# Eight-block transformer on eight cores: more zero products, another order in the latent attention, the attention's end by key tiles

## The chip, the cores and the metric

One Trainium2 chip, eight cores. Each core runs the same program on its own batch element (256 tokens of 128 features); the cores never exchange data. The metric is the device time of the slowest core in microseconds (us), as a median of runs. The three runs of the kernel before lie within 0.9%.

## The reference, cut to what matters

`x` is [8, 256, 128] and passes eight blocks, each `x = x + tanh(gate) * block(layernorm(x))`: an mLSTM cell, a mixture of experts, an attention over a context, a mixture, a multi-query attention, a latent attention with a mixture behind it, an attention over the context, a mixture. All four attentions compute, per head of 4 or 8 features,

```python
scores = einsum('bhqd,bhkd->bhqk', q, k) * scale
attn = softmax(scores, axis=-1)
out = einsum('bhqk,bhkd->bqhd', attn, v)
```

The latent attention takes its queries, keys and values from the same tokens:

```python
Q = (hs @ q_w + q_b).reshape(B, S, H, HD).transpose(0, 2, 1, 3)
K = (hs @ k_w + k_b).reshape(B, S, H, KPH).transpose(0, 2, 1, 3)
V = (hs @ v_w + v_b).reshape(B, S, H, KPH).transpose(0, 2, 1, 3)
scores = jnp.einsum('bhsk,bhtk->bhst', Q[..., :KPH], K) / math.sqrt(KPH)
```

## The kernel before

The program is a list of eight **stages** (0 to 7), one for each block. Each stage gives every engine a straight list of instructions, and each engine works through the lists of all stages in the order in which they are written; semaphores are all that holds one engine for another. So the order of the work is the order of the code. SP issues the loads; a weight piece waits for a free slot in a ring of four, which POOL or DVE frees when it has made the low halves.

A stage begins with the layer norm: DVE computes statistics (L75, L76), ACT the root (L92), DVE `xn` (L82), PE turns it (L116), ACT copies it to `xnT` (L128). **Zero products** stand between the real ones: `warm_up` (L99) issues so many products of a 128x128 by a 128x512 matrix in f16 into a PSUM bank whose contents are not used. Their counts are the tables `WARM` (ahead of the turn of stage i), `WARM_TURNED` (behind it) and `WARM_OUT` (around an output projection). Both operands are `NM`, which holds zeros at first and a few columns of negative maxima later.

An **attention** has 16 heads in four groups of four, 256 queries and 256 keys in two tiles of 128. PE projects the queries of a group (L1152); DVE packs them in f16 parts (`Qs`). For each head PE computes scores with the queries on the partitions (`max_scores`, L1183, banks 0 and 1 in turn) and DVE takes their maxima (L1372). POOL (for group 3 DVE, L1398 and L1399) makes the shifts `NM` of the maxima, PE turns them (`turn`, L1195), DVE adds them to the queries (`shift_q`, L1406). PE then computes the scores again, turned, with the shift (`scores_T`, L1208, banks 2 to 5), in two units a group; ACT takes the exponential of a unit of 1024 columns at once (L1335); PE weighs the values with it (`weigh`, L1222, 16 instructions a group, 8 for each key tile); ACT copies the result out (L1347); PE turns it to tokens (`turn_out`, L1232, into banks 2 and 3); and DVE divides by the sums (L1429, L1430). Since banks 2 and 3 are needed by the scores, the first two groups are turned only behind the seventh of eight exponentials, ahead of the last weighing.

In stages 2, 4 and 6 a product over the scores uses all 128 rows of the array. In **stage 5**, the latent attention, the keys of a head lie in 32 rows, so L1183 and L1208 use 32 rows each, and each group has two projections, queries (L1152) and keys (L1155), and two packs (L1357, L1359). Its fourth projection stands behind the first scores of group 0; its values (L1170, with a bias product of one row, L1171) behind the scores of heads 2 and 3.

In stage 4, **the choice** picks a context token for each query: DVE finds the largest score (L1489 to L1496), PE turns the one-hot rows (L1457), ACT copies them, PE picks keys and values (L1461, L1466), ACT and DVE place the keys.

POOL also makes the low halves of the next mixture's weights in quarters of a piece (L177), in stage 2 three behind each group's shifts.

## Time and profile before

| | us |
|---|---|
| runs | 260.68, 261.93, 262.85 (median 261.93) |
| the profiled execution's own time | 262.15 |
| its span on the slowest core, core 0 | 260.1 |
| spans of the eight cores | 260.1, 258.7, 256.6, 254.8, 256.5, 256.9, 259.0, 257.5 |
| mean granted TensorE clock, cores 0 to 7 | 0.914, 0.918, 0.933, 0.940, 0.933, 0.924, 0.920, 0.933 |
| busy on core 0: PE, DVE, ACT, POOL | 226.8, 173.4, 161.6, 52.0 |

A row of the timeline merges several like instructions; the number in brackets at its end is the idle time of the engine before it, and what ended it.

### The profile page before, as it was taken

The page shows a single profiled execution, that of the slowest core. Times are in us where ns is not written, and L with a number is a line of the kernel's source. Part 1 is how long each engine was busy: PE and PEld are TensorE (multiplying, and loading weights), DVE is VectorE, ACT ScalarE, POOL GpSimd, SP SyncE. Part 2 cuts the span into 40 slices and gives each one's busy share as a digit, 9 for nine tenths or more (in the row PEclk, how much of TensorE's full clock was granted, in tenths as well). Part 3 has the DMA queues.
Part 4 walks back from the last instruction along what each step waited for, and adds up shares of the span by engine and source line. Part 5 has one row for each costly group of instructions (what it writes and reads, how often), then busy time and mean ns, then how long its engine had stood idle before and what let it go on. Part 6 is the DMA issues. An engine that isn't in the chain of part 4 may idle for free.

```text
span 260.1 us, 4672 instructions; the slowest of 8 cores (254.8 to 260.1 us)
## 1 busy us (share of the span) xinstructions
PE 226.8 (87%) x1665; PEld 153.8 (59%) x1665; DVE 173.4 (67%) x518; ACT 161.6 (62%) x308; POOL 52.0 (20%) x103
## 2 busy tenths in 40 slices
PE   6779999995999999999984899888898799799973
PEld 2369689992454589999852444453233686354462
DVE  4546976899793778888886881357721627792696
ACT  3667698963566886769736377262674854666640
POOL 7000214440193015456800110001000000010000
PEclk9975899999799999999997799886557999999999
DMA  6999517970025002963000000000000000000000
GB/s 124 289 346 326 191 27 181 318 249 1 0 82 164 0 3 82 277 221 93 0 0 0 3 0 3 24 18 0 3 0 0 3 1 0 0 3 4 0 0 20
DMA packets 6574, 19.86 MB, mean 76 GB/s; under 512 B 1044, under 2 KB 3220, under 8 KB 6040
## 3 DMA queue, kind: packets, MB, share of 16 engines
q1 hardware_dynamic: 6552, 19.57, 25.1%
q8 instruction: 13, 0.21, 0.3%
q14 instruction: 9, 0.07, 0.1%
HBM read 18.91 MB, written 0.13 MB: 73 GB/s over the span
## 4 chain that ended last, share of the span: by engine, by line
PE 58%; DVE 28%; ACT 6%; issue 4%; DMA 2%; SPq 1%; DVEq 0%; ACTq 0%
PE ps L559 13%; DVE small L1372 8%; PE ps L816 7%; PE ps L1222 7%; PE ps L603 6%; DVE x L897 4%; PE ps L1208 4%; PE ps L1183 4%; PE ps L1152 3%; PE ps L104 2%; PE ps L1232 2%; DMA consts<-in_consts 2%; DVE xn L82 2%; DVE P L885 2%; PE ps L288 1%
## 5 line engine op out<-in xcount | busy, mean ns | idle before, releaser
L1372 DVE TENSOR_REDUCE small<-ps 128x2 f32<-128x512 f32 x64 | 41.5, 688 | 5.3 <-PE ps L1183 5.2
L1335 ACT ACTIVATE P<-ps 128x1024 f32<-128x1024 f32 x32 | 32.0, 1023 | 18.4 <-PE ps L1208 18.1
L816 PE MATMUL ps<-w_down,P 128*128 128x128 f32 x244 | 32.6, 278 | 4.3 <-DVE x L897 2.5
L559 PE MATMUL ps<-x_hi,w_hi 128*128 128x256 f16 x129 | 35.2, 273 | 0.3
L897 DVE SCALAR_TENSOR_TENSOR x<-ps,G,x 128x128 f32<-128x128 f32 x96 | 29.2, 346 | 9.0 <-PE ps L816 7.9
L559 PE MATMUL ps<-x_lo,w_hi 128*128 128x256 f16 x129 | 35.2, 273 | 0.0
L559 PE MATMUL ps<-x_hi,w_lo 128*128 128x256 f16 x129 | 35.2, 273 | 0.0
L816 PEld LDWEIGHTS ps<-w_down,P 128*128 128x128 f32 x244 | 29.5, 192 | 6.3 <-issue 5.8
L177 POOL TENSOR_TENSOR w_lo<-ring,w_hi 128x256 f16<-128x256 f32 (+2 forms) x22 | 27.3, 1260 | 28.5 <-ACT ring L168 28.5
L104 PE MATMUL ps<-NM 128*128 128x512 f16 x100 | 28.2, 412 | 3.0 <-POOL NM L1771 1.8
L1387 POOL TENSOR_TENSOR NM<-small,shift_down 128x8 f16<-128x8 f32 x12 | 2.8, 231 | 109.2 <-DVE small L1372 109.0
L1183 PE MATMUL ps<-KZ,Qs 128*128 128x256 f16 x96 | 19.0, 297 | 4.0 <-DVE KZ L1363 1.4
L166 ACT ACTIVATE w_hi<-ring 128x1024 f16<-128x1024 f32 (+3 forms) x27 | 19.3, 715 | 1.2 <-DMA ring<-in_l0f_up 1.2
L885 DVE SCALAR_TENSOR_TENSOR P<-ps,PL 128x512 f32<-128x512 f32 (+1 forms) x23 | 15.6, 680 | 5.8 <-ACT PL L864 4.4
L864 ACT ACTIVATE PL<-ps 128x512 f32<-128x512 f32 (+1 forms) x23 | 13.3, 585 | 9.9 <-PE ps L559 9.7
L104 PEld LDWEIGHTS ps<-NM 128*128 128x128 f16 x100 | 10.7, 110 | 12.2 <-POOL NM L1771 1.8
L603 PE MATMUL ps<-w_down,P 128*128 128x128 f32 x128 | 15.5, 276 | 0.0
L1429 DVE RECIPROCAL small<-ps 128x32 f32<-128x32 f32 x4 | 1.4, 358 | 20.7 <-PE ps L1232 20.7
L1183 PEld LDWEIGHTS ps<-KZ,Qs 128*128 128x128 f16 x96 | 7.5, 102 | 13.1 <-issue 4.9
L1208 PE MATMUL ps<-Qaug,KZ 128*128 128x256 f16 x96 | 14.0, 273 | 1.2 <-DVE Qaug L1406 1.2
L603 PEld LDWEIGHTS ps<-w_down,P 128*128 128x128 f32 x128 | 14.8, 192 | 0.2
L168 ACT ACTIVATE ring<-ring 128x256 f32<-128x256 f32 (+2 forms) x22 | 14.9, 677 | 0.0
(284 smaller groups left out, 416.4 us busy)
## 6 DMA issues: line engine op xcount, KB each, us to landing
ring<-in_l1f_up SPq DMA_DIRECT2D x9, 512.0 KB, 4.7
w_down<-in_l1f_dn SPq DMA_DIRECT2D x1, 2304.0 KB, 18.7
ring<-in_l0f_up SPq DMA_DIRECT2D x4, 512.0 KB, 10.5
w_down<-in_l0f_dn SPq DMA_DIRECT2D x1, 2048.0 KB, 19.5
l0f_aux<-in_l0f_aux SPq DMA_DIRECT2D x1, 1108.0 KB, 14.0
w_down<-in_l2f_dn SPq DMA_DIRECT2D x1, 1024.0 KB, 7.6
ring<-in_l2f_up SPq DMA_DIRECT2D x2, 512.0 KB, 7.0
w_l2m<-in_l2m SPq DMA_DIRECT2D x1, 724.5 KB, 9.5
```

Of the source, the lines that this page charges most:

```text
L104: nc.tensor.matmul(k.ps[:, bank, :], k.shift_zeros[:, 0:P], k.shift_zeros[:, :], start=True, stop=True)
L166: ins = nc.scalar.activation(self.k.w_hi[:, at + a:at + b], piece, ACT.Copy, scale=W_SCALE)
L177: ins = nc.gpsimd.tensor_tensor(self.k.w_lo[:, at + a:at + b], self.k.ring[:, p % RING, a:b], self.k.w_hi[:, at + a:at + b], ALU.subtract)
L559: ins = nc.tensor.matmul(out, w[:, at:at + P], x[:, :], start=(n == 0), stop=(n == 2))
L603: ins = nc.tensor.matmul(down(e)[:, t, :], H[e % R][:, b, t * P:(t + 1) * P], w2, start=(b == 0), stop=(b == NF - 1))
L816: ins = nc.tensor.matmul(y[:, n * N + t * P:n * N + (t + 1) * P], h[:, i * N + t * P:i * N + (t + 1) * P], k.dn[self.tag][:, blk * P:(blk ...
L885: nc.vector.scalar_tensor_tensor(self.raw[u % self.RAW][:, 0:n], k.ps[:, self.banks(u)[-1][0], 0:n], 1.0 / W_SCALE, self.sg[u % 2][:, 0:n] ...
L897: ins = nc.vector.scalar_tensor_tensor(k.x[:, t, :], self.y(u)[:, n * N + t * P:n * N + (t + 1) * P], gate, k.x[:, t, :], ALU.mult, ALU.add)
L1183: ins = nc.tensor.matmul(k.ps[:, j % 2, t * N:(t + 1) * N], k.Qs[self.rows(j), g, t * P:(t + 1) * P], self.head_keys(g, j), start=True, st ...
L1208: ins = nc.tensor.matmul(k.ps[:, 2 + j, t * N:(t + 1) * N], self.head_keys(g, j)[:, t * P:(t + 1) * P], k.Qaug[self.rows(j), g % 2, :], st ...
L1335: nc.scalar.activation(k.P32[:, u % 4, :], s, ACT.Exp, scale=self.scale).then_inc(self.s_ex, 1)
L1372: nc.vector.tensor_reduce(self.mx[:, g % 2, :, j], k.ps[:, j % 2, :].rearrange("p (t n) -> p t n", t=T), X_AXIS, ALU.max).then_inc(self.s_ ...
```

## The change

1. **Zero products.** They read a buffer of their own, `zeros`, and no longer `NM`. Their number grows by 48: 10 in stage 0 (`WARM_MIX`), 6 ahead of stage 2's turn, 15 in the choice (`WARM_CHOICE`), 1 in each output projection of stages 4 and 5, 4 ahead of stage 5's turn, 6 in the latent attention (`WARM_OWN`, two in each of groups 0 to 2), 5 behind stage 5's output projection (`WARM_LATENT`).
2. **The latent attention.** Its fourth projection and its values go ahead of the scores of heads 2 and 3, the values into bank 6; ACT's fourth pair of copies goes ahead of all exponentials.
3. **The end of each attention.** The last exponential is two of 512 columns, one for each key tile, and the last weighing starts behind the first of them. Outputs are turned into banks 0 and 1: group 0's behind the turn of the last shifts, group 1's ahead of the last weighing. One key projection of stage 3 goes to bank 2.
4. **Weight quarters.** In stage 2 the last three quarters on POOL wait for DVE's shifts of group 3.

```diff
-WARM = (0, 8, 9, 8, 7, 2, 8, 12)
+WARM = (0, 8, 15, 8, 7, 6, 8, 12)
-WARM_OUT = (4, 1)
+WARM_OUT = (4, 2)
+WARM_LATENT = 5
+WARM_CHOICE = (5, 4, 6)
+WARM_MIX = (4, 3, 3)
+WARM_OWN = 2
...
-        for r in (0, 1, 3):
+        for r in (0, 1):
             mask(r)
+        warm_up(nc, k, WARM_MIX[0], 7)
         pe.wait_ge(s_a, 1)
         mask(2)
         turn(0, a_)
+        warm_up(nc, k, WARM_MIX[1], 7)
+        mask(3)
...
         turn(1, em)
+        pe.wait_ge(s_d, 1)
+        warm_up(nc, k, WARM_MIX[2], 4)
...
-        self.O = k.ps[:, 2:4, :].rearrange("p t (h e) -> p t h e", h=NHEAD)
+        self.O = k.ps[:, 0:2, :].rearrange("p t (h e) -> p t h e", h=NHEAD)
...
         self.max_scores(pe, 0, (0, 1))
         if self.keys == "ctx":
             self.proj(pe, 2)
+        if self.own:
+            self.proj(pe, 3)
+            self.own_values(pe)
         self.max_scores(pe, 0, (2, 3))
-        if self.own:
-            self.own_values(pe)
-        else:
+        if not self.own:
             self.add_hi(pe, 2)
             self.proj(pe, 3)
...
         for g in range(GROUPS):
             self.turn(pe, g)
+            if g == GROUPS - 1:
+                self.turn_out(pe, 0)
             if g + 1 < GROUPS:
                 self.max_scores(pe, g + 1, (2, 3))
+            if self.own and g + 1 < GROUPS:
+                if g:
+                    pe.wait_ge(self.s_ex, self.b_ex + 2 * g - 1)
+                warm_up(nc, k, WARM_OWN, 2)
             self.scores_T(pe, 2 * g)
-            if self.own and g == 0:
-                self.proj(pe, 3)
...
         self.weigh(pe, GROUPS - 2)
-        pe.wait_ge(self.s_ex, self.b_ex + self.UNITS - 1)
-        for g in range(GROUPS - 2):
-            self.turn_out(pe, g)
-        self.weigh(pe, GROUPS - 1)
+        self.turn_out(pe, 1)
+        for t in range(T):
+            self.weigh(pe, GROUPS - 1, (t,))
...
+            if u < self.UNITS - 1:
+                nc.scalar.activation(k.P32[:, u % 4, :], s, ACT.Exp, scale=self.scale).then_inc(self.s_ex, 1)
+            else:
+                probs = k.P32[:, u % 4, :].rearrange("p (j s q) -> p j s q", j=2, s=T)
+                for t in range(T):
+                    nc.scalar.activation(probs[:, :, t, :], k.ps[:, 4:6, t * N:(t + 1) * N], ACT.Exp,
+                                         scale=self.scale).then_inc(self.s_ex, 1)
-            if self.own and u == 1:
-                self.proj_hi(act, 3)
...
+        warm_up(nc, k, WARM_CHOICE[0], 6)
         pe.wait_ge(self.s_oh, 1)
...
+        warm_up(nc, k, WARM_CHOICE[1], 2)
         pe.wait_ge(self.s_ohT, 1)
...
+        warm_up(nc, k, WARM_CHOICE[2], 2)
         pe.wait_ge(self.s_chosen, 1)
...
+                if g == GROUPS - 1:
+                    pool.wait_ge(a.s_nm, a.b_nm + GROUPS)
                 for i in range(3 * g, 3 * g + 3):
                     k.loads.make_lo(nc, pool, pieces[i // 4], i % 4, 4)
...
         nc.tensor.matmul(k.ps[:, 1, 0:N], lat.w_out[0:rows, :], k.attnT[0:rows, :], start=True, stop=True).then_inc(lat.s_o, 1)
+        warm_up(nc, k, WARM_LATENT)
         g.tensor(pe)
...
-        k.shift_zeros = k.NM[:, :, :, :].rearrange("p r t n -> p (r t n)")
+        k.shift_zeros = sb("zeros", [P, 4 * P], F16)[:, :]
...
-        late = [ContextKeys(nc, k, att[3], part, (1, 1, 0)[part]) for part in range(3)]
+        late = [ContextKeys(nc, k, att[3], part, (2, 1, 0)[part]) for part in range(3)]
```

In the latent attention PE stood before like this behind its first three projections (`PL` holds its keys, `w_l2m` its weights; what a row waits for is in brackets):

```order
L1183 MATMUL ps<-PL,Qs 128x256 [waits att_packed]
L1183 MATMUL ps<-PL,Qs 128x256 x3
L1183 MATMUL ps<-PL,Qs 128x256 [waits att_maxima,att_packed]
L1183 MATMUL ps<-PL,Qs 128x256
L1183 MATMUL ps<-PL,Qs 128x256 [waits att_maxima]
L1183 MATMUL ps<-PL,Qs 128x256
L1170 MATMUL ps<-w_l2m,xnT 128x64 [waits att_packed]
L1171 MATMUL ps<-w_l2m,ones 128x64
L1170 MATMUL ps<-w_l2m,xnT 128x64
L1171 MATMUL ps<-w_l2m,ones 128x64
```

And now (L1190 is the old L1183, L1160 and L1163 the fourth projection, L1177 and L1178 the values):

```order
L1190 MATMUL ps<-PL,Qs 128x256 [waits att_packed]
L1190 MATMUL ps<-PL,Qs 128x256 x3
L1160 MATMUL ps<-xnT,w_l2m 128x256 [waits att_packed]
L1163 MATMUL ps<-xnT,w_l2m 128x256
L1177 MATMUL ps<-w_l2m,xnT 128x64
L1178 MATMUL ps<-w_l2m,ones 128x64
L1177 MATMUL ps<-w_l2m,xnT 128x64
L1178 MATMUL ps<-w_l2m,ones 128x64
L1190 MATMUL ps<-PL,Qs 128x256 [waits att_maxima,att_packed]
L1190 MATMUL ps<-PL,Qs 128x256
```

The fourth projection and the values now stand ahead of the scores of heads 2 and 3, for which DVE's next maxima wait. Further down on PE, from the turn of group 0's shifts on, stood before:

```order
L1195 MATMUL ps<-identh,NM 128x128 [waits att_shifts]
L1195 MATMUL ps<-identh,NM 128x128
L1183 MATMUL ps<-PL,Qs 128x256 [waits att_maxima,att_packed]
L1183 MATMUL ps<-PL,Qs 128x256
L1183 MATMUL ps<-PL,Qs 128x256 [waits att_maxima]
L1183 MATMUL ps<-PL,Qs 128x256
L1208 MATMUL ps<-Qaug,PL 128x256 [waits att_q_shifted]
L1208 MATMUL ps<-Qaug,PL 128x256 x3
L1152 MATMUL ps<-xnT,w_l2m 128x256 [waits l2m_values_copied,att_packed]
L1155 MATMUL ps<-xnT,w_l2m 128x256
```

And now:

```order
L1204 MATMUL ps<-identh,NM 128x128 [waits l2m_values_copied,att_shifts]
L1204 MATMUL ps<-identh,NM 128x128
L1190 MATMUL ps<-PL,Qs 128x256 [waits att_maxima,att_packed]
L1190 MATMUL ps<-PL,Qs 128x256
L1190 MATMUL ps<-PL,Qs 128x256 [waits att_maxima]
L1190 MATMUL ps<-PL,Qs 128x256
L108 MATMUL ps<-zeros 128x512 x2
L1217 MATMUL ps<-Qaug,PL 128x256 [waits att_q_shifted]
L1217 MATMUL ps<-Qaug,PL 128x256 x3
```

Two zero products stand ahead of the first turned scores, and the projection behind them is gone. At the end of every attention (here stage 2) ACT had before, from the fifth exponential on:

```order
L1335 ACTIVATE P<-ps 128x1024 [waits att_weighed,att_scores_T] x2
L1347 ACTIVATE PL<-ps 128x256 [waits att_weighed]
L1335 ACTIVATE P<-ps 128x1024 [waits att_weighed,att_scores_T] x2
L1347 ACTIVATE PL<-ps 128x256 [waits att_weighed] x2
L1342 ACT_TABLE_LOAD
```

And now (L1348 and L1352 are exponentials, L1363 copies of weighed values):

```order
L1348 ACTIVATE P<-ps 128x1024 [waits att_weighed,att_scores_T] x2
L1363 ACTIVATE PL<-ps 128x256 [waits att_weighed]
L1348 ACTIVATE P<-ps 128x1024 [waits att_weighed,att_scores_T]
L1352 ACTIVATE P<-ps 128x2x256 [waits att_weighed,att_scores_T]
L1352 ACTIVATE P<-ps 128x2x256
L1363 ACTIVATE PL<-ps 128x256 [waits att_weighed] x2
```

The eighth exponential has become two of half its columns; PE's last weighing waits for them one after the other.

## Rows read from the trace of the kernel before

**Rows 1.** The page's first line: span of the slowest core, and of all eight.

```profile
span 260.1 us, 4672 instructions; the slowest of 8 cores (254.8 to 260.1 us)
```

**Rows 2.** Stretches of core 0: length, busy us of each engine (instructions), PEclk, DMA share, GB/s.

```profile
21.00:27.00 6.00, 6.00 (x24) 5.43 (x24) 4.43 (x13) 3.99 (x9) 0.00 (x0) 0.50 0.93 314
90.00:126.00 36.00, 35.95 (x327) 33.42 (x327) 29.33 (x87) 28.49 (x39) 17.38 (x9) 1.00 0.41 122
141.00:146.00 5.00, 3.20 (x13) 1.70 (x13) 4.26 (x8) 0.80 (x3) 0.18 (x2) 0.50 0.00 0
167.50:170.50 3.00, 3.00 (x8) 1.99 (x9) 0.00 (x0) 0.35 (x2) 0.00 (x0) 0.50 0.11 27
178.00:198.00 20.00, 18.46 (x133) 6.11 (x131) 8.84 (x18) 10.57 (x15) 1.19 (x6) 0.50 0.00 1
```

**Rows 3.** Timeline of core 0, stage 2: start, length, instruction, count, idle time before.

```profile
61.50 0.61 DVE L715 SCALAR_TENSOR_TENSOR x<-PH,small,x 128x128 f32<-128x128 f32 x2
...
63.62 0.78 PE L116 MATMUL ps<-early,xn 128*128 128x128 f32 x2 [1.56 <-DVE xn L82]
...
86.44 0.48 DVE L1522 SCALAR_TENSOR_TENSOR x<-attn,tanh_g,x 128x256 f32<-128x256 f32 x1
```

**Rows 4.** Timeline of core 3, the same two ends of stages.

```profile
59.11 0.61 DVE L715 SCALAR_TENSOR_TENSOR x<-PH,small,x 128x128 f32<-128x128 f32 x2
...
83.32 0.48 DVE L1522 SCALAR_TENSOR_TENSOR x<-attn,tanh_g,x 128x256 f32<-128x256 f32 x1
```

**Rows 5.** Timeline of core 0, stage 4.

```profile
138.77 0.40 PE L1457 MATMUL ps<-identh,P 128*128 128x128 f16 x4 [1.03 <-DVE P L1496]
...
140.22 0.61 PE L1461 MATMUL ps<-P,Kc 128*128 128x256 f16 x2 [1.05 <-ACT P L1474]
...
142.37 1.01 PE L1183 MATMUL ps<-KZ,Qs 128*128 128x256 f16 x4 [1.35 <-DVE KZ L1363]
...
142.99 1.29 DVE L1372 TENSOR_REDUCE small<-ps 128x2 f32<-128x512 f32 x2 [0.25 <-PE ps L1183]
...
147.68 0.28 DVE L1406 TENSOR_TENSOR Qaug<-ps,Qs 128x256 f16<-128x256 f16 x1
```

**Rows 6.** Timeline of core 0, stage 5.

```profile
166.93 0.93 PE L116 MATMUL ps<-early,xn 128*128 128x128 f32 x2 [0.76 <-DVE xn L82]
...
171.57 0.48 DVE L1357 SCALAR_TENSOR_TENSOR Qs<-ps,w_l2m,hi 128x256 f16<-128x256 f32 x1 [4.24 <-ACT hi L1300]
...
174.59 0.43 PE L1170 MATMUL ps<-w_l2m,xnT 128*128 128x64 f32 x2
...
181.62 1.29 DVE L1372 TENSOR_REDUCE small<-ps 128x2 f32<-128x512 f32 x2 [1.86 <-PE ps L1183]
...
198.89 0.29 DVE L1430 TENSOR_TENSOR attn<-ps,small 128x128 f32<-128x128 f32 x1
...
201.80 0.61 PE L479 MATMUL ps<-w_l2m,xnT 128*128 128x8 f32 x4 [0.99 <-ACT xnT L1602]
```

**Rows 7.** Timeline of core 0, stage 6.

```profile
222.97 0.94 DVE L1357 SCALAR_TENSOR_TENSOR Qs<-ps,w_l3x,hi 128x256 f16<-128x256 f32 x2 [2.15 <-ACT hi L1296]
...
223.94 3.83 DVE L1372 TENSOR_REDUCE small<-ps 128x2 f32<-128x512 f32 x6
...
227.69 0.28 DVE L1406 TENSOR_TENSOR Qaug<-ps,Qs 128x256 f16<-128x256 f16 x1
...
237.63 1.94 ACT L1335 ACTIVATE P<-ps 128x1024 f32<-128x1024 f32 x2 [0.48 <-PE ps L1208]
...
239.62 1.07 PE L1222 MATMUL ps<-P,V 128*32 128x256 f32 x16
...
241.47 2.75 PE L104 MATMUL ps<-NM 128*128 128x512 f16 x12
...
242.06 0.42 DVE L1430 TENSOR_TENSOR attn<-ps,small 128x256 f32<-128x256 f32 x1
```

**Rows 8.** The page's costliest groups: busy us, mean ns of one, idle time before.

```profile
L864 ACT ACTIVATE PL<-ps 128x512 f32<-128x512 f32 (+1 forms) x23 | 13.3, 585 | 9.9 <-PE ps L559 9.7
```

More of the change, by code:

```diff
@@ L1087 @@
     UNITS = 2 * GROUPS
+    EXPS = UNITS + 1
     def __init__(self, nc, k, n, tag, ln, kd, dv, scale, w, K, V, in_sem, keys, bias=None, bias_v=None, done=None):
@@ L1101, in __init__ @@
         self.b_mx = self.b_rd = NHEAD * n
-        self.b_st = self.b_ex = self.UNITS * n
+        self.b_st, self.b_ex = self.UNITS * n, self.EXPS * n
         if bias is not None:
@@ L1149, in proj @@
             pe.wait_ge(self.s_prep, self.b_prep + 1)
-            if self.own:
-                pe.wait_ge(self.s_vc, 1)
         ins = nc.tensor.matmul(self.q_psum(g), self.w["q"][:, g * P:(g + 1) * P], k.xnT[:, :], start=True,
@@ L1166, in own_values @@
         nc, k, nv = self.nc, self.k, NHEAD * self.dv
-        pe.wait_ge(self.s_prep, self.b_prep + 1)
         for t in range(T):
-            out = k.ps[:, 7, t * P:t * P + nv]
+            out = k.ps[:, 6, t * P:t * P + nv]
             nc.tensor.matmul(out, k.xnT[:, t * P:(t + 1) * P], self.w["v"][:, 0:nv], start=True, stop=False)
@@ L1191, in turn @@
             pe.wait_ge(self.s_qa, self.b_qa + g)
+        if g == 0 and self.own:
+            pe.wait_ge(self.s_vc, 1)
         if g == 3:
@@ L1214, in weigh @@
         nc, k = self.nc, self.k
-        pe.wait_ge(self.s_ex, self.b_ex + 2 * g + 2)
+        pe.wait_ge(self.s_ex, self.b_ex + 2 * g + 2 + (1 if g == GROUPS - 1 and T - 1 in parts else 0))
         if g >= 2 and 0 in parts:
@@ L1231, in turn_out @@
         for t in range(T):
-            ins = nc.tensor.transpose(k.ps[:, 2 + t, g * P:(g + 1) * P], self.OS[g][:, t * P:(t + 1) * P], k.ident)
+            ins = nc.tensor.transpose(k.ps[:, t, g * P:(g + 1) * P], self.OS[g][:, t * P:(t + 1) * P], k.ident)
         if g == GROUPS - 1:
@@ L1251, in tensor @@
             self.proj(pe, 2)
+        if self.own:
+            self.proj(pe, 3)
+            self.own_values(pe)
         self.max_scores(pe, 0, (2, 3))
-        if self.own:
-            self.own_values(pe)
-        else:
+        if not self.own:
             self.add_hi(pe, 2)
@@ L1320, in scalar @@
             self.choice_scalar(act)
+        for g in range(2 if self.keys == "ctx" else 3, GROUPS):
+            self.proj_hi(act, g)
         if self.own:
             act.wait_ge(self.s_v, 1)
-            values_copy(nc, k, self, 7).then_inc(self.s_vc, 1)
-        for g in range(2 if self.keys == "ctx" else 3, GROUPS):
-            if not (self.own and g == 3):
-                self.proj_hi(act, g)
+            values_copy(nc, k, self, 6).then_inc(self.s_vc, 1)
         for g in self.summed:
@@ L1334, in scalar @@
             s = k.ps[:, 2 + 2 * hc:4 + 2 * hc, :].rearrange("p a b -> p (a b)")
-            nc.scalar.activation(k.P32[:, u % 4, :], s, ACT.Exp, scale=self.scale).then_inc(self.s_ex, 1)
-            if self.own and u == 1:
-                self.proj_hi(act, 3)
+            if u < self.UNITS - 1:
[5 more added lines that the diff above has]
+                                         scale=self.scale).then_inc(self.s_ex, 1)
             if u in (3, 5):
@@ L1771, in _ @@
                 nc.gpsimd.memset(k.shift_zeros.bitcast(F32), 0.0).then_inc(k.s_fill, 1)
+                nc.gpsimd.memset(k.NM[:, :, :, :].rearrange("p r t n -> p (r t n)").bitcast(F32), 0.0)
                 nc.gpsimd.memset(k.ones[:, :], 1.0)
```

## The prediction

> **What bounds the kernel now.** I read the spans of all cores first, then the table of stretches with the granted clock, then the timeline of the slowest core, stage by stage, beside that of a faster core. The span is 260.1 us on the slowest core and 254.8 on the fastest [rows 1], with the same program on each; the work is the same, so something outside the list of instructions makes the 5 us. The stretches [rows 2] show it: in stage 3 (90 to 126 us) PE is occupied for 35.95 of 36.00 us at a granted clock of 1.00, the level of 2.4 GHz, while the stretches at 21 to 27, 141 to 146, 167.5 to 170.5 and 178 to 198 us are at 0.50, the level of 1.2 GHz, where each product takes twice as long. The reader is to see what PE did ahead of them: it waited for DVE and ACT in the layer norms and in the choice [rows 5], and in stage 5 it had products of 32 rows and of one row. The last stretch is the odd one: PE counts as occupied for 18.46 of 20.00 us, and the clock still stays at 0.50. The Trainium skill ("TensorE: Matmul & The Clock Gate", Part 1) says that the gate follows how busy the PE has been; by that this stretch would be at the full clock, and the trace disagrees. What changes in the sum by it is rival B.
>
> The stages that the change leaves alone (1, 3, 7 and the mixture of stage 5) I cost at nothing. Nearly all of what it may bring is clock, and the second part is the end of each attention.
>
> **The price of one product.** At the full clock 12 zero products take 2.75 us [rows 7], 0.23 each with the last one's tail; at half the clock I take twice that, 0.46.
>
> **Stages 0 and 1.** The ten products of `WARM_MIX` stand where PE waits for DVE's scans, for the mask and for the first weighted scores, so at the full clock (10 x 0.23 = 2.3 us) I cost them at nothing. Core 0, with half clock in 21 to 27, ends stage 1 at 61.50 + 0.61 = 62.11 us [rows 3], core 3 at 59.11 + 0.61 = 59.72 [rows 4]. If the products hold the clock as core 3 had it, core 0 gains 2.4. Ends: 0, and 3.5, as core 3 itself may not be at the full clock throughout. I take **-2.4**, the measured difference.
>
> **Stage 2.** Six more products take 1.4 us and PE idles 1.56 ahead of the turn [rows 3]: hidden. Core 0 takes 86.92 - 62.11 = 24.81 for the stage, core 3 takes 83.80 - 59.72 = 24.08 [rows 3, 4]. **-0.7**, between 0 and -0.7. The weight quarters leave DVE's last shifts alone; POOL's work ends later, but stage 3, which needs the weights, begins only behind 86.9. I take -0.2, between 0 and -0.4.
>
> **Stage 4.** The 15 products stand in three waits of PE, for DVE's one-hot rows, ACT's copy and the placed keys: 1.03, 1.05 and 1.35 us idle [rows 5], against 5, 4 and 6 products of 0.23, so 1.15, 0.92 and 1.38. They fit within 0.1 us if the clock is full when they start. What the half clock costs: from the first maxima to the first shifted queries 147.68 - 142.99 = 4.69 us [rows 5], the same work in stage 6 at the full clock 227.69 - 223.94 = 3.75 [rows 7]. **-0.9**, between 0 and -1.4 (the picks at 140.22 are slow too).
>
> **Stage 5, up to the first pack.** Four more products (0.9 us) fill the 0.76 us that PE idles ahead of the turn [rows 6]. From 167.5 to 170.5 PE is occupied throughout at half the clock [rows 2], with the projections that the first pack waits for; at the full clock these 3 us would take half as long, less the latency that no clock shortens. **-0.9**, between 0 and -1.5.
>
> **Stage 5, from the first pack to the division.** Now 198.89 - 171.57 = 27.3 us [rows 6]. Stage 6 does the same at the full clock in 242.06 - 222.97 = 19.1 [rows 7]. The latent attention has six packs more on DVE (0.48 each [rows 6], 2.9). The fourth projection and the values now stand ahead of the scores of heads 2 and 3: four rows of value products, of at most 0.43 each [rows 6], and the projection, while DVE has a pack and two maxima to do; I charge 0.7. The end is 0.3 shorter, below. At the full clock throughout that makes 19.1 + 2.9 + 0.7 - 0.3 = 22.4, a gain of 4.9. With the half clock throughout the gain is what the moved projection frees (DVE idled 1.86 us behind it [rows 6], and the turned outputs cost less) less six products of 0.46, 2.8: about +0.5, between -0.5 and +1.5. Which of the two? Behind the values PE still has only thin products for some 5 us, until the first zero products; so I expect the clock to fall once more there, as it had by 178 [rows 2]. But then, in groups 1 and 2, the zero products of 128 rows stand beside the weighing, and products without a pause are what PE did in 21 to 27 and 167.5 to 170.5 [rows 2], behind which the clock came back. I take half of the gain, **-2.5**. The five products behind the projection (1.15 us) meet 0.99 us of idle time [rows 6]: nothing at the full clock.
>
> **The ends of the attentions in stages 2, 4 and 6.** The seventh and eighth exponentials take 237.63 to 239.57, and the last weighing starts at 239.62 [rows 7]. Half an exponential is 0.585, from a row of ACT on 512 columns [rows 8]; so the first half ends at 237.63 + 0.97 + 0.585 = 239.19 and the second at 239.77. The weighing's first 8 products could start 0.4 us earlier, and the pair of turned outputs that still stands ahead of it takes some of that. **-0.3** a stage, -0.9 in all, between 0 and -1.2. I charge the turn of group 0 nothing: it lies in the wait for the shifted queries.
>
> **The sum** is -2.4 - 0.7 - 0.2 - 0.9 - 0.9 - 2.5 - 0.9 = -8.5 us. The profiled execution took 262.15 (span 260.1 and 2.05 around it), 0.2 above the median of the runs, 261.93. So 261.9 - 8.5 = **253.4 us**. Own range of this case: 250.5 to 256.
>
> **Rivals.**
> A. The clock stays full in the whole latent attention: 2.4 more, **251.0**. For it: the projections now stand in one piece with the values. Against: the thin stretch is still there. 0.14.
> B. The latent attention stays at half the clock as now, occupied or not: +0.5 instead of -2.5, **256.4**. For it: 18.46 of 20 us occupied did not lift it [rows 2]. Against: six products of full height are new there. 0.20.
> C. The products change no clock and fit their gaps, as they may where the half clock comes from something that core 0 has and core 3 has not: only the ends of attentions and the moved projection are left, -1 to -2, **260.5**. 0.08.
> D. Slower: the products meet the half clock and outgrow their gaps. At 0.46 each the choice overruns by 2.3 - 1.0, 1.8 - 1.1 and 2.8 - 1.4, together 3.4; stage 2 by 15 x 0.46 less 9 x 0.23 and 1.56, 3.3; stage 5 by 1.5 ahead of the turn, 2.8 inside and 1.3 behind. Sum 12.3, less 1.4 for the ends: **272.8**. It decides when the granted clock is at 0.50 where these rows start: one such stage of 3.3 us already outweighs the ends. Against: the zero products in place now (stage 6 and 7, 0.23 each) start at the full clock. 0.04.
> E. A load limit. The clock in dense work is 1.00 [rows 2]. The Trainium skill (same page, Part 1) tells of a peak-current limit, 13/16 of the clock once three cores of a die run dense products, which zero operands do not trip; by that rule more dense work on eight cores would speak against the change. The trace shows no such level. If it came, stage 3's 36 occupied us would grow by 36 x 3/13 = 8.3 us and the other two mixtures by about half of that together, and the kernel would end near **266**. 0.02.
>
> The forecast has 0.52. Which of 48 products hold the clock differs from core to core, and the slowest of eight counts, so both sides of the range are wide: 247.5 (A, with every other term at its better end) to 258.5 (B, with one stage not held). About 1% (2.6 us) is what a measurement of this kernel can tell from no change. Faster: the forecast, A and B, and a little of C: 0.87. Same: most of C, 0.08. Slower: D and E, 0.05.
>
> **What would show it.** PEclk at 1.00 in stages 0, 2 and 4 and at the start of stage 5 on every core; the stretch at 0.50 in stage 5 under 12 us instead of 20; the maxima of group 1 no longer 1.86 us idle; the last weighing as two rows of eight, the first starting 0.3 us behind the middle of the last exponential. I am wrong if the idle time ahead of L1457, L1461 and the scores of stage 4 disappears and the row behind starts later than now, if the latent stretch stays at 0.50 from end to end, or if another core than core 0 loses in stage 1 what core 0 gains in stage 0.

## The result

The changed kernel takes **253.23 us** (median of 4 runs, 252.92 to 254.28), the kernel before, beside it, 261.8: ratio 0.968, 95% interval 0.963 to 0.973. The forecast was 253.4. A second series gave 253.48 us and 0.9711 (0.9672 to 0.9749).

The page's first line answers to [rows 1]:

```profile
span 251.5 us, 4769 instructions; the slowest of 8 cores (249.0 to 251.5 us)
```

**The clock.** Stretches of the changed kernel, first on core 2, the slowest, then on core 4, then on core 0. Columns as in [rows 2], with PEclk third from the end:

```profile
20.00:26.00 6.00, 5.13 (x30) 3.58 (x29) 5.55 (x20) 4.93 (x13) 0.00 (x0) 1.00 0.96 294
62.00:66.00 4.00, 3.08 (x18) 1.77 (x17) 3.12 (x6) 2.53 (x4) 0.00 (x0) 1.00 0.00 0
134.00:143.00 9.00, 7.56 (x54) 3.46 (x52) 6.95 (x15) 3.90 (x9) 0.60 (x3) 1.00 0.00 0
162.00:168.00 6.00, 5.56 (x33) 4.25 (x32) 2.95 (x6) 4.58 (x9) 0.00 (x0) 1.00 0.10 25
169.00:179.40 10.40, 9.22 (x56) 2.40 (x60) 7.56 (x16) 2.99 (x4) 1.79 (x9) 0.50 0.01 2
179.40:186.00 6.60, 6.60 (x44) 1.60 (x40) 3.46 (x8) 3.80 (x5) 0.00 (x0) 0.50 0.00 0
...
170.20:180.30 10.10, 9.26 (x60) 2.39 (x60) 7.17 (x15) 4.35 (x5) 1.18 (x6) 0.50 0.01 2
180.40:186.00 5.60, 5.22 (x70) 1.85 (x68) 1.97 (x5) 4.29 (x7) 0.00 (x0) 1.00 0.00 0
...
27.90:31.20 3.30, 3.00 (x15) 2.11 (x16) 3.02 (x16) 2.22 (x6) 0.00 (x0) 0.50 0.75 259
```

The stretches at 0.50 in stages 0 and 4 and at the fronts of stages 2 and 5 are at 1.00 now, on all eight cores. The long one in stage 5 remains: 10.2 us on six cores, 17.1 us on cores 2 and 7, and these two are the slowest. Cores 0 and 5 have a short one at the start of stage 1, as cores 4 and 7 had it before. In stage 3 (90 to 126 us) the clock is 1.00, as before.

**Stage 5** on core 2, timeline, answering to [rows 6]:

```profile
164.47 0.48 DVE L1373 SCALAR_TENSOR_TENSOR Qs<-ps,w_l2m,hi 128x256 f16<-128x256 f32 x1 [3.15 <-ACT hi L1313]
...
165.72 0.70 PE L1160 MATMUL ps<-xnT,w_l2m 128*128 128x256 f32 x2
...
172.25 1.03 PE L108 MATMUL ps<-zeros 128*128 128x512 f16 x2
...
173.21 0.63 PE L1217 MATMUL ps<-Qaug,PL 32*128 32x256 f16 x8
...
174.28 1.29 DVE L1388 TENSOR_REDUCE small<-ps 128x2 f32<-128x512 f32 x2 [1.24 <-PE ps L1190]
...
179.32 1.29 DVE L1388 TENSOR_REDUCE small<-ps 128x2 f32<-128x512 f32 x2 [1.57 <-PE ps L1190]
...
190.56 0.29 DVE L1446 TENSOR_TENSOR attn<-ps,small 128x128 f32<-128x128 f32 x1
```

From the first pack to the division it is 190.56 - 164.47 = 26.1 us, against 27.3 before. On core 4 it is 24.2 (163.82 to 187.99). A pair of zero products costs 1.03 us here, and the scores stand right behind it. The maxima of groups 2 and 3 still wait, 1.24 and 1.57 us. The first of these waits is the 1.86 us of [rows 6], which the prediction ascribed to group 1 and expected to be gone.

**All stages.** A stage ends with the last row in which DVE writes `x`; stage 5 is cut where its attention is added, ahead of the mixture's results. Lengths in us, means of the eight cores of each profiled execution, in brackets the shortest and longest. Stages 3 and 7 are 45.67 and 14.93 in every run, the mixture of stage 5 is 16.1 to 16.2.

| kernel | median | ratio | 0 | 1 | 2 | 4 | 5, attention | 6 |
|---|---|---|---|---|---|---|---|---|
| before | 261.93 | | 25.05 | 35.73 | 24.62 | 31.84 | 37.20 (36.3 to 38.1) | 24.09 |
| the change | 253.23 | 0.968 | 23.68 | 35.34 | 23.62 | 30.43 | 34.25 (33.7 to 35.8) | 23.80 |
| e1 order alone | 257.63 | 0.985 | 24.70 | 35.65 | 24.29 | 31.54 | 34.49 (34.1 to 34.7) | 23.80 |
| e2 none in latent | 252.94 | 0.969 | 23.59 | 35.22 | 23.61 | 30.43 | 32.96 (32.8 to 33.1) | 23.80 |
| e3 held | 252.16 | 0.966 | 23.51 | 35.37 | 23.61 | 30.43 | 33.20 (32.4 to 34.8) | 23.80 |
| e4 thin rows | 255.21 | 0.977 | 23.39 | 35.53 | 23.62 | 30.43 | 36.38 (35.7 to 36.6) | 23.80 |
| e5 in the waits | 250.12 | 0.956 | 24.00 | 35.35 | 23.61 | 30.43 | 31.49 (31.5 to 31.5) | 23.80 |
| e6 products alone | 256.43 | 0.981 | 23.56 | 35.89 | 24.08 | 30.72 | 35.86 (35.3 to 36.9) | 24.09 |
| e7 exponential whole | 254.52 | 0.974 | 23.46 | 35.21 | 23.91 | 30.72 | 35.09 (34.1 to 36.2) | 24.09 |
| e8 more in stage 1 | 252.58 | 0.966 | 23.39 | 35.29 | 23.61 | 30.43 | 33.15 (32.8 to 34.3) | 23.80 |
| e9 everywhere | 250.32 | 0.958 | 23.60 | 35.04 | 23.61 | 30.43 | 31.49 (31.5 to 31.5) | 23.80 |
| e10 the change again | 253.48 | 0.971 | 23.65 | 35.22 | 23.61 | 30.43 | 33.74 (33.7 to 33.8) | 23.80 |
| e11 projection back | 254.78 | 0.974 | 23.61 | 35.40 | 23.61 | 30.43 | 35.32 (35.0 to 35.7) | 23.80 |
| e12 from the start | 249.76 | 0.955 | 23.45 | 35.04 | 23.61 | 30.43 | 31.62 (31.5 to 32.6) | 23.80 |

The reader is to see how quiet the columns 2, 4 and 6 are: stages 4 and 6 repeat within 0.03 us on all cores of all runs that share their code and clock. So one profiled execution separates terms of 0.2 us there, which the times of whole runs cannot. In stages 0, 1 and 5 it does not, since the clock falls at other places in each execution: the changed kernel itself has 34.25 us in one profile and 33.74 in the other (e10).

### The profile page after: what moved, and what is told of

It is laid out like the page before. It is cut to its first block, busy times and chain, and to the rows that moved or that the text cites. A ratio compares the mean times of both kernels' runs of the same rounds, so it can differ in the third digit from the quotient of the medians.

```text
span 251.5 us, 4769 instructions; the slowest of 8 cores (249.0 to 251.5 us)
## 1 busy us (share of the span) xinstructions
PE 225.8 (90%) x1713; PEld 149.4 (59%) x1713; DVE 172.5 (69%) x518; ACT 161.8 (64%) x312; POOL 52.2 (21%) x104
## 4 chain that ended last, share of the span: by engine, by line
PE 55%; DVE 27%; ACT 9%; issue 5%; DMA 2%; SPq 1%; DVEq 0%; ACTq 0%
PE ps L568 12%; DVE small L1388 9%; PE ps L1231 7%; PE ps L825 7%; PE ps L612 6%; PE ps L1217 5%; PE ps L108 4%; PE ps L1190 4%; DVE x L906 3%; DMA consts<-in_consts 2%; ACT w_hi L170 2%; DVE xn L86 2%; PE ps L1160 2%; DVE P L894 2%; PE ps L1241 1%
## 5 line engine op out<-in xcount | busy, mean ns | idle before, releaser
L108 PE MATMUL ps<-zeros 128*128 128x512 f16 x148 | 40.3, 402 | 3.0 <-POOL zeros L1793 1.8
L1348 ACT ACTIVATE P<-ps 128x1024 f32<-128x1024 f32 x28 | 28.3, 1024 | 21.2 <-PE ps L1217 21.0
L825 PE MATMUL ps<-w_down,P 128*128 128x128 f32 x244 | 32.6, 278 | 4.3 <-DVE x L906 2.5
L181 POOL TENSOR_TENSOR w_lo<-ring,w_hi 128x256 f16<-128x256 f32 (+2 forms) x22 | 27.3, 1260 | 28.0 <-ACT ring L172 26.7
L108 PEld LDWEIGHTS ps<-zeros 128*128 128x128 f16 x148 | 14.6, 105 | 17.1 <-issue 2.8
L1190 PE MATMUL ps<-KZ,Qs 128*128 128x256 f16 x96 | 17.5, 274 | 3.6 <-DVE small L1388 1.1
L568 PEld LDWEIGHTS ps<-x_hi,w_hi 128*128 128x128 f16 x129 | 12.8, 99 | 2.3 <-issue 0.8
L1231 PE MATMUL ps<-P,V 128*32 128x256 f32 x192 | 14.1, 388 | 0.0
```

What stands on the lines that cost most here:

```text
L108: nc.tensor.matmul(k.ps[:, bank, :], k.shift_zeros[:, 0:P], k.shift_zeros[:, :], start=True, stop=True)
L181: ins = nc.gpsimd.tensor_tensor(self.k.w_lo[:, at + a:at + b], self.k.ring[:, p % RING, a:b], self.k.w_hi[:, at + a:at + b], ALU.subtract)
L568: ins = nc.tensor.matmul(out, w[:, at:at + P], x[:, :], start=(n == 0), stop=(n == 2))
L825: ins = nc.tensor.matmul(y[:, n * N + t * P:n * N + (t + 1) * P], h[:, i * N + t * P:i * N + (t + 1) * P], k.dn[self.tag][:, blk * P:(blk ...
L1190: ins = nc.tensor.matmul(k.ps[:, j % 2, t * N:(t + 1) * N], k.Qs[self.rows(j), g, t * P:(t + 1) * P], self.head_keys(g, j), start=True, st ...
L1231: ins = nc.tensor.matmul(self.OT[g][self.head(j), :], self.V[:, s, 0 if self.mqa else HG * g + j, :], probs[:, j, s, :], start=(s == 0), s ...
```

## The experiments

The first theory was the prediction's: the products bring the clock, the clock brings most of the gain, in the latent attention too. Its rival: the order brings it.

**e1, the order alone.** All new zero products out again:

```diff
-WARM = (0, 8, 15, 8, 7, 6, 8, 12)
+WARM = (0, 8, 9, 8, 7, 2, 8, 12)
-WARM_OUT, WARM_LATENT, WARM_CHOICE, WARM_MIX, WARM_OWN = (4, 2), 5, (5, 4, 6), (4, 3, 3), 2
+WARM_OUT, WARM_LATENT, WARM_CHOICE, WARM_MIX, WARM_OWN = (4, 1), 0, (0, 0, 0), (0, 0, 0), 0
```

> The changed kernel with every zero product that the change added taken out again (the three tables back at their old numbers, the five rows behind the latent projection, the choice, stage 0 and the latent attention at none); the moved fourth projection, the weight quarters and the ends of the attentions stay. Theory 1 (the clock is most of the gain): the half clock is back in stage 0 on some core, in stage 4 and at the front of stage 5, so the ends (-0.9), the quarters (-0.2) and the moved projection (0 to -2.3) are left: 258.5 to 261, ratio to the kernel before 0.987 to 0.997. Theory 2 (the new order is most of the gain, the products only fill waits): 254 to 256, ratio about 0.975.

257.63 us, 0.985 (0.978 to 0.992): between the two. The half clock is back in stages 0, 2, 4 and at the front of 5, and these stages are longer. But the latent attention is 34.49 us, hardly longer than the change's 34.25, though it is at 0.50 from 175.6 to 189.2 us on core 0 and its front is slow too. There the order had most of the gain. Part of that is clock all the same: with the new order alone the stretch at 0.50 lasts 13.7 us on every core, with the old one it lasted 17.1 to 20.5.

**e2, no zero products in the latent attention.** `WARM_OWN = 0`, nothing else.

> The changed kernel without the six products ahead of the transposed scores in the latent attention. Theory 1 (they bring the clock back within the attention and pay for themselves): the granted clock stays at 0.50 from about 170 us to the end of the attention on every core, first pack to division 27 us instead of 26.1 on the slowest core and 24.2 on the fast ones; 254 to 256.5 us. Theory 2 (on the cores that set the time, where the stretch at 0.50 lasts 17 us, the products cost at the half clock, 3 x 1.03 us, what they bring): 251 to 253 us, same as the change or faster, although the stretch is longer. Theory 3 (the values and the projection in one piece lift the clock anyway): a stretch no longer than now and about 252.

252.94 us, not to be told from the change; the stage is *shorter*, 32.96 us, by 1.3 against the first profile of the change and by 0.8 against the second (e10). Stretch and timeline on core 0:

```profile
168.70:182.20 13.50, 12.57 (x90) 3.42 (x88) 10.63 (x22) 6.71 (x8) 1.78 (x9) 0.50 0.01 1
...
163.97 0.48 DVE L1373 SCALAR_TENSOR_TENSOR Qs<-ps,w_l2m,hi 128x256 f16<-128x256 f32 x1 [3.15 <-ACT hi L1313]
...
170.27 0.28 DVE L1422 TENSOR_TENSOR Qaug<-ps,Qs 128x256 f16<-128x256 f16 x1
170.47 3.53 DVE L1388 TENSOR_REDUCE small<-ps 128x2 f32<-128x512 f32 x5
...
171.22 0.39 PE L1217 MATMUL ps<-Qaug,PL 32*128 32x256 f16 x2
...
182.20 0.29 DVE L1422 TENSOR_TENSOR Qaug<-ps,Qs 128x256 f16<-128x256 f16 x1 [1.65 <-PE ps L1204]
...
187.05 0.29 DVE L1446 TENSOR_TENSOR attn<-ps,small 128x128 f32<-128x128 f32 x1
```

The clock is at 0.50 from 168.6 to 182.3 us, and yet first pack to division takes 187.05 - 163.97 = 23.1 us: the scores begin 0.95 us behind the shifted queries (170.27) instead of 2.4 (170.77 to 173.21 in the change on core 2), and DVE reduces five maxima without a pause. Theory 2 holds, and for all cores, not for the slow ones alone.

**e3 and e4, holding the clock with full rows, and with thin rows.** e3 makes 18 of the six products: four ahead of each row of transposed scores instead of two, and six more where PE had only thin work, that is, products on 32 rows (the changed tables are written in one line here):

```diff
-WARM_OWN = 2
+WARM_OWN, WARM_THIN = 4, (4, 2)
         self.max_scores(pe, 0, (2, 3))
+        if self.own:
+            warm_up(nc, k, WARM_THIN[0], 2)
...
             self.turn(pe, g)
+            if self.own and g == 0:
+                warm_up(nc, k, WARM_THIN[1], 2)
```

> The changed kernel with more products of full height in the latent attention: four behind the first maxima's products of heads 2 and 3, two behind the first turn, and four instead of two ahead of each row of transposed scores, 18 instead of 6. Theory 1 (the clock fell at 169 us because PE had only thin products there): no stretch at 0.50 in stage 5 on any core, first pack to division 22 to 23 us, all cores within 1 us of each other, 248 to 250 us. Theory 2 (the fall comes from the waits and the thin rows all the same, and the products meet the half clock): 12 more at 0.5 us, of which half in waits of PE, so 254 to 257 us.

e4 is e3 with these 18 products on the first 32 rows: `k.shift_zeros[0:BLK, 0:P], k.shift_zeros[0:BLK, :]`.

> The same 18 products at the same places, each on 32 rows of the array instead of 128: PE is occupied as long as with full rows. Theory 1 (rows of 32 leave the clock low however long PE is occupied, as 18.46 of 20 us at 0.50 in the kernel before suggest): the latent attention is at 0.50 from about 170 us to its end on every core, and 18 products of 0.5 us cost up to 4 us more than six: 255 to 259 us. Theory 2 (the clock follows how long PE is occupied, whatever the rows): as with full rows, 248 to 250 us.

e3: 252.16 us, between the two theories. Three cores (0, 4, 7) keep 1.00 through the attention and take 32.4 us; the others fall once, for 3.4 or 6.8 us. So products of full height there can hold the clock, but at 32.4 the full clock is only 0.5 us better than e2 at the half one: 12 of the 18 products stand ahead of the scores.

e4: 255.21 us, theory 1. First e3, then e4, both on core 0: the stretch; then the group of the zero products in e4 (busy us, mean ns of one):

```profile
171.50:188.00 16.50, 15.07 (x147) 5.59 (x145) 7.87 (x19) 10.72 (x15) 1.19 (x6) 1.00 0.00 1
...
171.50:188.00 16.50, 15.87 (x110) 4.78 (x112) 9.22 (x20) 6.78 (x8) 1.19 (x6) 0.50 0.00 1
...
L109 PE MATMUL ps<-zeros 32*128 32x512 f16 x18 | 7.7, 566 | 0.0
```

In e4 PE is occupied for 15.87 of 16.50 us and the clock stays at 0.50, on every core, for 13.7 to 17.1 us. The same products on 128 rows held it on three cores and cut the stretch to 3.4 or 6.8 us on the others, with PE occupied for 15.07 us of the same window. The Trainium skill ("TensorE: Matmul & The Clock Gate", Part 1) has the gate follow how busy the PE has been; the pair shows that the time in which PE is occupied does not settle it: the products on 32 rows did not do what those on 128 rows did.

**e5, the products where PE waits.** The latent attention has 18 again, at other places. Six stand behind the first maxima's products of heads 2 and 3. In group 0 two stand behind the turn, and three are left ahead of the scores. In groups 1 and 2 four and three stand behind the turn, not ahead of the scores. Four more stand ahead of stage 1's turn, for the stretch on core 0 above.

```diff
-WARM = (0, 8, 15, 8, 7, 6, 8, 12)
+WARM = (0, 12, 15, 8, 7, 6, 8, 12)
+WARM_OWN, WARM_THIN = (3, 4, 3), (6, 2)
...
             self.turn(pe, g)
+            if self.own and g == 0:
+                warm_up(nc, k, WARM_THIN[1], 2)
+            elif self.own and g + 1 < GROUPS:
+                pe.wait_ge(self.s_ex, self.b_ex + 2 * g - 1)
+                warm_up(nc, k, WARM_OWN[g], 2)
```

> The changed kernel with the latent attention's zero products put where PE waits: six behind the first maxima's products of heads 2 and 3, two behind the first turn, three ahead of the first transposed scores, four and three directly behind the second and third turn instead of ahead of the scores; and 12 instead of 8 products ahead of the layer norm's turn of stage 1. Theory 1 (the clock fell for want of two or three products around 168 us and 25 us, and what the earlier variant lost on the path were the rows directly ahead of the transposed scores): 1.00 on every core from about 10 us to the end of the last mixture, stage 5 up to the mixture in 32.0 us on every core instead of 32.4 to 34.8, slowest span near 247.5, 249 to 250.5 us. Theory 2 (rows that fall short of the mark on some core remain, or the products are on the path wherever they stand): 251.5 to 253 us, as the variant before.

250.12 us, 0.956 (0.952 to 0.960). Stage 5 up to the mixture is 31.5 us on every core, 0.9 less than on the cores of e3 that kept the full clock with as many products. Core 1, the stretch and the timeline:

```profile
168.00:182.00 14.00, 11.68 (x120) 4.14 (x122) 11.62 (x24) 7.24 (x12) 1.78 (x9) 1.00 0.01 1
...
164.18 0.48 DVE L1379 SCALAR_TENSOR_TENSOR Qs<-ps,w_l2m,hi 128x256 f16<-128x256 f32 x1 [3.15 <-ACT hi L1319]
...
167.75 1.47 PE L109 MATMUL ps<-zeros 128*128 128x512 f16 x6
...
169.15 0.48 PE L1191 MATMUL ps<-PL,Qs 32*128 32x256 f16 x4
...
173.13 1.29 DVE L1394 TENSOR_REDUCE small<-ps 128x2 f32<-128x512 f32 x2 [0.57 <-PE ps L1191]
...
175.40 2.54 DVE L1394 TENSOR_REDUCE small<-ps 128x2 f32<-128x512 f32 x4
...
179.00 1.29 DVE L1394 TENSOR_REDUCE small<-ps 128x2 f32<-128x512 f32 x2 [0.68 <-PE ps L1191]
...
185.97 0.29 DVE L1452 TENSOR_TENSOR attn<-ps,small 128x128 f32<-128x128 f32 x1
```

First pack to division: 21.8 us, 1.3 less than e2. The products are not free here either: DVE idles 0.57 and 0.68 us for maxima whose products stand behind three zero products each. Theory 1 held for stages 1 and 5, not "on every core": cores 0 and 5 fell in stage 0 (20.0 and 19.6 us), and core 5, with a span of 250.1 us where the others have 246.7 to 248.2, set that execution's time.

**e6, the products without the new order.** The kernel before with the products of stages 0, 2, 4 and 5, without the six in the latent attention; old order, old ends, old quarters.

> The kernel before with the new zero products of stages 0, 2, 4, 5 (ahead of the turn and behind the projection) and their own buffer, without the six in the latent attention, and without the moved fourth projection and values, the new ends of the attentions and the moved weight quarters. It stands to the variant without products in the latent attention (252.94 us) as the old order to the new. Theory 1 (the order of the latent attention is worth more than the prediction gave it: 3 us or more of stage 5, the ends 0.3 a stage, the quarters 0.2): 256.5 to 258 us, stage 5 up to the mixture 36 us instead of 33. Theory 2 (as predicted, the moved projection frees about 0.5 to 1.5 us): 254 to 255.5 us.

256.43 us, at the edge of theory 1. Against e2, which differs by points 2 to 4 of the change: stage 5 35.86 - 32.96 = 2.9 us, stage 4 0.29, stage 6 0.29, stage 2 0.47. The clock differs with the order here too: stage 5 is at 0.50 for 17.1 to 20.5 us in e6, for 13.7 in e2.

**e7, the last exponential whole.** `EXPS = UNITS`, one activation of 1024 columns, both halves of the last weighing behind it; the turned outputs stay where the change put them.

> The changed kernel with the last exponential in one piece again, both halves of the last weighing behind it; the turned outputs stay in their new places. Theory 1 (the halves are what shortens the ends): stages 2, 4 and 6 each 0.3 us longer (24.1 instead of 23.8 in stage 6), the division behind the last exponential later by as much, 254 to 254.6 us. Theory 2 (the earlier turned outputs are what shortens them): stages unchanged within 0.1 us, 253.2 us.

254.52 us, theory 1: stages 4 and 6 are 0.29 longer, as long as in e6, so the halves are the whole gain at the ends. In stage 2, 23.91 against 24.08 in e6 leaves 0.17. That is the quarters' share by elimination, as the new places of the turned outputs gave nothing in stages 4 and 6. Stage 6, e7 on core 6, then the change on core 2:

```profile
229.71 1.94 ACT L1348 ACTIVATE P<-ps 128x1024 f32<-128x1024 f32 x2 [0.48 <-PE ps L1217]
...
231.70 1.07 PE L1231 MATMUL ps<-P,V 128*32 128x256 f32 x16 [0.22 <-ACT P L1348]
...
233.75 0.36 DVE L1445 RECIPROCAL small<-ps 128x32 f32<-128x32 f32 x1 [4.75 <-PE ps L1241]
```

```profile
229.31 1.03 ACT L1348 ACTIVATE P<-ps 128x1024 f32<-128x1024 f32 x1 [0.48 <-PE ps L1217]
...
230.23 1.08 ACT L1352 ACTIVATE P<-ps 128x512 f32<-128x512 f32 x2
...
231.01 1.07 PE L1231 MATMUL ps<-P,V 128*32 128x256 f32 x16
...
233.07 0.36 DVE L1445 RECIPROCAL small<-ps 128x32 f32<-128x32 f32 x1 [4.46 <-PE ps L1241]
```

From the seventh exponential to the reciprocal it is 4.04 us with one piece, 3.76 with two, although the two pieces end 0.06 us later on ACT.

**e8, e2 with 12 instead of 8 products ahead of stage 1's turn.**

> The variant without products in the latent attention, with 12 instead of 8 products ahead of the layer norm's turn of stage 1, where PE idled 0.98 us and the clock fell on one or two cores. Theory 1 (four products more in that wait hold the clock on all cores): no core at 0.50 between 24 and 33 us, the slowest core 1 to 1.4 us earlier behind stage 1, 251.3 to 252 us. Theory 2 (they outlast the wait or fall outside the stretch that counts): a core still at 0.50 there, or stage 1 later by 0.2 to 0.4 us, 252.9 to 253.3 us.

252.58 us, 0.966 (0.962 to 0.970): not to be told from e2. No core falls at the start of stage 1 any more, but cores 0 and 4 did at 20.4 and 20.6 us, in stage 0, and core 0, the slowest, was then at 0.50 for 17.1 us in stage 5. The slowest of eight counts, so one leak closed does not show while another is open.

**e9, also in stage 0, and e12, also at the start.** e9 is e5 with eight products of 128 columns behind the gates' second turn, in columns of bank 3 that the scores leave free; e12 is e9 with `WARM_UP = 10`.

```diff
         turn(1, em)
+        for _ in range(8):
+            nc.tensor.matmul(k.ps[:, 3, W3:], k.shift_zeros[:, 0:P], k.shift_zeros[:, 0:P], start=True, stop=True)
```

> The variant held in the waits with eight more zero products of 128 columns in stage 0, behind the second turn of the gates, where PE waits 0.86 us for the first decay; there two cores had fallen to 0.50 at 19.6 and 20.0 us and ended 1 to 3 us behind the others. Theory 1 (that wait is the last place where the clock falls): 1.00 on every core from 11 us to the last mixture, spans of all cores within 1.5 us, slowest 248 us, 249 to 250 us. Theory 2 (the products end late, delay the weighted scores on every core, or the clock falls in the next wait): 250 to 251 us, with a core still behind by over 1.5 us.

> The variant held everywhere with ten instead of eight zero products at the very start: one core got the full clock only at 11.3 us, the others between 5.5 and 7.2, and ended stage 0 1.6 us behind them (25.15 instead of 23.4 us). Theory 1 (two products more fill the 0.5 us in which PE waits for the first loads, and every core rises at 5 to 8 us): all cores within 1 us, slowest span 247 us, 248.8 to 249.5 us. Theory 2 (they delay the first transposes by 0.4 us on every core, or the loads themselves make that core late): 249.8 to 250.8 us.

e9: 250.32 us, 0.958 (0.954 to 0.962). Every core is at 1.00 from its first rise to the last mixture, and still core 0 has a span of 248.5 against 246.5 to 247.0: it got the full clock only at 11.3 us, the others between 5.5 and 7.2. Theory 1 held for the clock; the time is in theory 2's range. e12: **249.76 us** (249.14 to 250.25), between the two theories, 0.955 (0.953 to 0.958), better than the change (0.9711, 0.9672 to 0.9749, in the second series) by 1.6%; from e5 and e9 it cannot be told apart. Mean granted clocks of its cores (e12), of core 2 and of the slowest:

```profile
core 2: 246.8 us, clock 1.000
core 3: 247.8 us, clock 0.988
```

The mean leaves out the time ahead of a core's first rise: the view gives 1.00 for it, but the eight zero products at the start of e9 take 3.60 us on core 0, 0.45 each, twice the 0.23 of [rows 7]. Core 3 fell once more in the latent attention (173.8 to 177.2 us), so the holding has little to spare there. All cores rose by 7.8 us, but that the two products at the start did it is not shown by one profile: without them all rose by 7.4 in the change, and two only at 10.3 and 10.7 in e10. Over six executions the slowest core's span is 247.1 to 248.4 us in e12 and 247.3 to 250.4 in e9.

**e10, the change again.**

> The changed kernel once more, as the mark for the variants of this series: 253 to 254 us, with one or two cores that carry a longer stretch at 0.50 in the latent attention (17 us) or lose 1.4 us at the start of stage 1.

253.48 us, as expected. In its profile all cores have the shorter stretch in stage 5 (33.7 to 33.8 us), and core 4 lost time at the start of stage 1 (36.48 us for the stage, the others 35.0).

**e11, the fourth projection back.** e2 with only `self.proj(pe, 3)` behind the first transposed scores again, and its copies on ACT behind the second exponential.

> The variant without products in the latent attention, with only the fourth projection put back to its old place behind the first transposed scores, and its copies on ACT behind the second exponential; the values stay in bank 6 and in one piece, the ends are the new ones. Theory 1 (at the half clock the projection's four products take 2.2 us there, and the maxima of group 2 and the exponentials of heads 2 and 3 stand behind them): stage 5 up to the mixture 35.5 to 36 us instead of 33, DVE idle 1.5 to 1.9 us ahead of the maxima of group 2, 255.2 to 256 us. Theory 2 (the wait for the copied values in bank 7 was what held the old order up): stage 5 33.0 to 33.8, 253 to 253.8 us.

254.78 us, a little under theory 1's range; stage 5 is 35.32 us, 2.36 more than e2. Core 0:

```profile
165.30 0.48 DVE L1377 SCALAR_TENSOR_TENSOR Qs<-ps,w_l2m,hi 128x256 f16<-128x256 f32 x1 [3.15 <-ACT hi L1314]
...
172.71 1.22 PE L1160 MATMUL ps<-xnT,w_l2m 128*128 128x256 f32 x2
...
173.72 1.06 PE L1163 MATMUL ps<-xnT,w_l2m 128*128 128x256 f32 x2
...
175.35 1.29 DVE L1392 TENSOR_REDUCE small<-ps 128x2 f32<-128x512 f32 x2 [1.86 <-PE ps L1190]
175.41 1.02 ACT L1350 ACTIVATE P<-ps 128x1024 f32<-128x1024 f32 x1 [1.53 <-PE ps L1217]
...
177.38 0.48 DVE L1377 SCALAR_TENSOR_TENSOR Qs<-ps,w_l2m,hi 128x256 f16<-128x256 f32 x1 [0.54 <-ACT hi L1314]
...
185.49 0.29 DVE L1426 TENSOR_TENSOR Qaug<-ps,Qs 128x256 f16<-128x256 f16 x1 [1.66 <-PE ps L1204]
...
191.18 0.29 DVE L1450 TENSOR_TENSOR attn<-ps,small 128x128 f32<-128x128 f32 x1
```

This is the mechanism of the order's gain. At the half clock the projection holds PE for 2 us; DVE idles 1.86 us for the maxima behind it (the 1.86 of [rows 6]), ACT 1.53 for its second exponential, and then DVE 0.54 for the copies that ACT now makes late. From the first pack to the last shifted queries it is 20.2 us (165.30 to 185.49) against 18.2 in e2 (163.97 to 182.20): 2.0 us of waits. To the division it is 25.9 against 23.1: 0.8 more come behind, because the half clock lasts to 188.5 us here, past the last shifted queries, and to 182.3 in e2. So the 2.4 us of e11 against e2 are the waits and a longer stretch at the half clock together. Of the 2.9 of e6 against e2 the other 0.5 is the end (0.3) and a rest that no run separates: three cores of e6 and one of e11 have a stretch of 20.5 us, and the values' new place was not tried alone.

## Why the prediction was right, point by point

Core 0 of before against core 2 of after, the slowest each time; the differences are of stage ends.

| step | forecast | measured |
|---|---|---|
| stages 0 and 1 | -2.4 | -3.2 |
| stage 2: clock, quarters, end | -0.7, -0.2, -0.3 | -1.2 in all (e6, e7: -0.55 to -0.7, -0.17, -0.29) |
| stage 4: clock, end | -0.9, -0.3 | -1.7 in all (end -0.29) |
| stage 5 up to the first pack | -0.9 | -1.1 |
| stage 5, first pack to division | -2.5 | -1.2 |
| stage 6: end | -0.3 | -0.3 |
| sum | -8.5 | -8.6 |

- **The ends and the quarters** were right, to 0.03 us.
- **Stages 0 and 1**: the mechanism was right, and core 2 ends stage 1 at 58.94 us, 0.8 ahead of core 3 of [rows 4], which I had named as possible. What I said would prove me wrong happened in part: cores 0 and 5 lose 1.2 us at the start of stage 1 (36.3 and 36.2 us for the stage, the others 35.0). They still end 1.1 us ahead of the slowest core, so it did not show.
- **Stage 4**: mis-sized by 0.5. The products fill the waits of [rows 5], and the rows behind run at the full clock: from the first maxima to the shifted queries it is 3.74 us (138.22 to 141.96) instead of 4.69, just the 0.95 I took. The rest, 0.4, lies between the picks and the first maxima; the slow picks I had named and put into the end of the range alone.
- **The latent attention** is the step that failed; errors of the other sign in stages 0, 1, 4 and 5 hid it, and that the sum came out within 0.1 us is luck. Its two ends were nearly right: full clock with products 22.4, measured 22.7 with 18 of them (e3, core 7, 163.34 to 186.05); half clock 26.8, measured 26.1 on core 2, where the stretch lasts 17.1 us. (The prediction calls its 0.5 a gain there; rival B adds it as a loss, and by the word it would be 255.4 and not 256.4.) Between them I took half, with the stretch at 0.50 under 12 us. On the six cores where it lasts 10.2 us that is near: core 4 gains 3.1 on the 27.3 of before. On cores 2 and 7, which set the time, it lasts 17.1 us and the gain is 1.2. Wrong was also what I made the time depend on. I let the clock decide over 4.4 us. But e2 has 23.1 with 13.7 us of it at the half clock and no product, e5 21.8 at the full clock with 18 products: with the new order the two are 1.3 us apart on these cores, 1.5 on the mean of the stage. What the full clock would give without products that hold it, no run shows. The old order costs up to 2.9 (e6 to e2, with 0.3 of it the end), and the six products cost 0.8 to 1.3 on the mean of the cores (33.74 and 34.25 against 32.96) and 2.8 on core 2. I had both of the last two numbers, 3.3 freed by the order and 2.8 for the products, but set them off against each other in the half-clock bound, as if the products were given. The order without the products, which is the kernel e2, I did not price.
- **The rivals.** A (clock full throughout) did not happen in the change. B happened on no core as written, but cores 2 and 7 came near its price. C: the products do change the clock; without them (e1) it is 4.4 us slower. D: in stages 2 and 4 the waits were at the full clock, where the products fit; inside the latent attention they met the half clock and cost as above, as D had it for that place. E: no level between 0.50 and 1.00 showed in any profile; core 2 of e12 has a mean of 1.000 from its rise at 5.1 us on, on eight busy cores. The limit that the Trainium skill describes (same page, Part 1) is not seen here; that zero operands leave it untouched, no run here tests.

## What to carry to other kernels

A half clock costs what the waiting engine notices: price it by taking the thing away from the path, not by doubling PE's busy time. Products that are to hold the clock belong behind the instruction after which PE waits, rather than ahead of the one that others wait for: at the full clock and with 18 of them, the two choices of place were 0.9 us apart (32.4 in e3, 31.5 in e5). Against no product at all (e2), six at the wrong places cost 0.8 to 1.3 us, and 18 at better ones gained 1.5. Where eight cores run alike and the slowest counts, look at all cores for each leak of clock, and close the others before judging one.

## What was not expected of the hardware

- Eighteen products on 32 rows left the clock at 0.50 while PE was occupied 15.87 of 16.50 us (e4); on 128 rows, at the same places, they held 1.00 on cores 0, 4 and 7 and cut the stretch to 3.4 or 6.8 us on the others (e3).
- The same program loses clock on other cores, and for other lengths, from one execution to the next: in stage 5 of the change 10.2 us on six cores and 17.1 on two, in e10 10.2 us on all eight.
